# A graph network layer's last stage: the scaling on POOL, three of five rows added by DVE in PSUM

## What was changed

POOL gets the product of the sums with `n_scale`. The boundary ZP between the rows that PE adds and those that DVE adds moves from four rows to two, so that of PE's sums matmuls only the first 512 columns stay; DVE adds the other three rows (768 columns) into PSUM instead of adding one row into SBUF. ACT makes three normed rows and DVE two (NA). The mean and the squared mean of the rows are held in PSUM (bank CS).

```diff
             row_sum = sb("row_sum", [P, RT, RJ])
             row_sq = sb("row_sq", [P, RT, RJ])
-            row_mean = sb("row_mean", [P, RT, RJ])
...
-            ZP = (RJ - 1) * F
-            NA = 4
+            ZP = 2 * F
+            NA = 3
...
             def _(dve):
-                def scale(c, slot, turn):
-
-                    if not in_res(c):
-                        dve.wait_ge(t_again[slot], (turn - RES // RT) * 16 + 16)
-                    t = kept(c, slot).rearrange("p (j f) -> p j f", f=F)
-                    dve.tensor_tensor(t, t, n_scale[:, :].unsqueeze(1).to_broadcast([P, RJ, F]), ALU.mult).then_inc(t_scaled, 1)
-
                 def relu_add(c, slot, between):
 
                     z = bank[:, XB[slot % 2]:XB[slot % 2] + 3, :].rearrange("p b n -> p (b n)")
                     dve.wait_ge(z_ready, c + 1)
-                    rest = kept(c, slot, slice(ZP, W))
-                    dve.tensor_tensor(rest, rest, z[:, ZP:W], ALU.add).then_inc(rest_ready, 1)
+                    dve.tensor_tensor(z[:, ZP:W], z[:, ZP:W], kept(c, slot, slice(ZP, W)), ALU.add).then_inc(rest_ready, 1)
                     for j in range(RJ):
-                        if j == RJ - 1:
+                        if j == ZP // F:
                             dve.wait_ge(rest_ready, c + 1)
-                        last = dve.scalar_tensor_tensor(out=kept(c, slot, row(j)), in0=z[:, row(j)] if j < RJ - 1 else rest,
+                        last = dve.scalar_tensor_tensor(out=kept(c, slot, row(j)), in0=z[:, row(j)],
                                                         scalar=0.0, in1=xr[:, slot % R, row(j)],
                                                         op0=ALU.max, op1=ALU.add, accum_out=row_sum[:, slot, j:j + 1])
...
+                def mean_at(slot):
+                    return bank[:, CS, slot * RJ:slot * RJ + RJ]
+
+                def square_at(slot):
+                    return bank[:, CS, (RT + slot) * RJ:(RT + slot) * RJ + RJ]
+
                 def variance_steps(c, slot):
-                    mean, var = row_mean[:, slot, :], row_var[:, slot, :]
+                    mean, var = mean_at(slot), square_at(slot)
...
-                        dve.tensor_tensor(var, mean, mean, ALU.mult).then_inc(small, 1)
+                        dve.scalar_tensor_tensor(out=var, in0=row_sum[:, slot, :], scalar=1.0 / F, in1=mean,
+                                                 op0=ALU.mult, op1=ALU.mult).then_inc(small, 1)
...
-                        dve.tensor_scalar(var, var, 0.0, EPS, ALU.max, ALU.add).then_inc(var_ready, 1)
+                        dve.tensor_scalar(row_var[:, slot, :], var, 0.0, EPS, ALU.max, ALU.add).then_inc(var_ready, 1)
...
-                    dve.scalar_tensor_tensor(out=row_shift[:, slot, :], in0=row_mean[:, slot, :], scalar=-1.0,
+                    dve.scalar_tensor_tensor(out=row_shift[:, slot, :], in0=mean_at(slot), scalar=-1.0,
                                              in1=row_rstd[:, slot, :], op0=ALU.mult, op1=ALU.mult).then_inc(coef, 1)
...
-                    if not (isinstance(c, int) and c == C - 1):
-                        scale(c + 1, (slot + 1) % RT, turn + (slot + 1) // RT)
...
-                sums_dve(dve, lambda: scale(0, 0, 0))
+                sums_dve(dve)
...
+            @block.gpsimd
+            def _(pool):
+                def scale(c, slot, turn):
+
+                    if not in_res(c):
+                        pool.wait_ge(t_again[slot], (turn - RES // RT) * 16 + 16)
+                        pass_waits(pool, "pool")
+                    t = kept(c, slot).rearrange("p (j f) -> p j f", f=F)
+                    pool.tensor_tensor(t, t, n_scale[:, :].unsqueeze(1).to_broadcast([P, RJ, F]), ALU.mult).then_inc(t_scaled, 1)
+
+                pool.wait_ge(bn2, 2)
+                chunks_in_order(pool, scale)
```

More of the change, by code:

```diff
@@ L1127, in sums_act, with sums_dve @@
                 bn_std(act, n_var[:, :], bn2_var, bn2_std)
-            def sums_dve(dve, scaled):
+            def sums_dve(dve):
                 dve.memset(shift_hl[:, :].bitcast(F32), 0.0)
@@ L1150, in sums_dve @@
                 bn_coefficients(dve, n_mean[:, :], n_var[:, :], gamma_row[:, :], beta_row[:, :],
-                                n_scale[:, :], n_shift[:, :], bn2, bn2_var, bn2_std, scaled)
+                                n_scale[:, :], n_shift[:, :], bn2, bn2_var, bn2_std)
                 def twice(t, r):
```

## What the kernel has to compute

```python
feat = concatenate([x[dst], x[src], edge_attr], axis=1)
h = silu(feat @ w_full1.T + b_full1) @ w_full2.T + b_full2
score = sigmoid(bn(h, gamma_int, beta_int))
m = silu(feat @ w_n1.T + b_n1) @ w_n2.T + b_n2
out = segment_sum(score * m, dst, num_segments=N)
# last stage: batch norm of the sums, residual, relu, residual, layer norm
y = relu(x + bn(out, gamma_bn, beta_bn))
return layernorm(x + y, axis=-1)
```

## The kernel as it stood

| | |
|---|---|
| median of three runs | 1104.0 us |
| the profiled execution's own time | 1100.77 us |
| its span | 1099.0 us |
| mean granted clock of TensorE | 0.945 of full speed |
| busy: PE, DVE, ACT, POOL | 960.9, 643.2, 593.2, 363.5 us |
| last stage | from about 881 us to the end |
| x load of a chunk, 640 KB | median 5.0 us from issue to landing |
| store of a chunk, 640 KB | median 6.0 us from issue to landing |

### Profiler output for the unedited kernel

The page is one execution under the profiler, slowest core; times in us unless marked ns, Lnnn a source line. Parts: engine busy times, 40 slices in busy tenths (PEclk is TensorE's granted clock), DMA queues, the critical chain, the costliest instruction groups (busy, mean ns, idle before and its releaser), DMA issues. The chain is left out here.

```text
span 1099.0 us, 16056 instructions
## 1 busy us (share of the span) xinstructions
PE 960.9 (87%) x4379; PEld 723.9 (66%) x4379; DVE 643.2 (59%) x1737; ACT 593.2 (54%) x1215; POOL 363.5 (33%) x356
## 2 busy tenths in 40 slices
PE   4999999999999999979998889889047799999884
PEld 3888888888888888768777777778025444444431
DVE  3355545554555555666556656566035688888665
ACT  3544444345544544445555555554048648888666
POOL 5645343544445342005455555557500000000000
PEclk8999999999999999989999988999568989999997
DMA  5867656877687766465666677764469738888995
GB/s 166 288 210 240 219 177 228 290 229 257 227 274 249 265 216 212 182 250 130 139 172 172 177 183 205 188 130 53 48 266 423 328 101 276 262 274 278 303 303 213
DMA packets 126247, 241.90 MB, mean 220 GB/s; under 512 B 11175, under 2 KB 88713, under 8 KB 123905
## 3 DMA queue, kind: packets, MB, share of 16 engines
q1 hardware_dynamic: 97104, 177.50, 48.4%
q0 software_dynamic: 23488, 38.42, 16.3%
q10 hardware_dynamic: 5616, 25.56, 5.6%
HBM read 143.79 MB, written 97.64 MB: 220 GB/s over the span
## 5 line engine op out<-in xcount | busy, mean ns | idle before, releaser
L408 POOL DMA_INDIRECT land<-in_x,cur x196 | 190.6, 973 | 75.9 <-issue 55.3
L446 POOL DMA_INDIRECT node_table<-sums,cur x98 | 160.5, 1638 | 150.4 <-DMA node_table<-sums,cur 98.1
L632 DVE TENSOR_TENSOR xa_lo<-bank,xa_hi 128x512 fp32r<-128x512 f32 (+1 forms) x78 | 52.0, 667 | 81.6 <-ACT xa_hi L467 81.6
L1230 PE MATMUL bank<-xr,ident 128*128 128x512 f32 (+1 forms) x234 | 96.3, 549 | 3.5 <-DMA xr<-in_x 3.5
L467 ACT ACTIVATE xa_hi<-bank 128x512 fp32r<-128x512 f32 (+1 forms) x78 | 45.3, 581 | 97.3 <-PE bank L847 97.3
L632 DVE TENSOR_TENSOR xb_lo<-bank,xb_hi 128x512 fp32r<-128x512 f32 x72 | 49.8, 691 | 77.5 <-ACT x L472 77.5
L847 PE MATMUL bank<-ident,land 128*128 128x128 f32 x588 | 89.6, 275 | 5.5 <-DMA land<-in_x,cur 4.9
L847 PEld LDWEIGHTS bank<-ident,land 128*128 128x128 f32 x588 | 74.1, 142 | 25.8 <-issue 4.7
L1388 ACT ACTIVATE ob<-res,row_shift,row_rstd 128x256 f32 (+1 forms) x154 | 79.5, 587 | 20.2 <-DVE row_shift L1300 19.5
L1169 PE MATMUL bank<-ob,ones_r 128*128 128x256 f32 x156 | 47.5, 442 | 48.9 <-ACT ob L1123 48.9
L1235 PE MATMUL bank<-res,ident 128*128 (+1 forms) x156 | 76.1, 611 | 11.8 <-DVE res L1251 11.8
(11 more groups left out here) (168 smaller groups left out, 2503.4 us busy)
## 6 DMA issues: line engine op xcount, KB each, us to landing
res<-node_table SPq DMA_DIRECT2D x48, 640.0 KB, 7.5
node_table<-zero SPq DMA_DIRECT2D x25, 1024.0 KB, 11.4
xr<-in_x SPq DMA_DIRECT2D x39, 640.0 KB, 5.0
out_rows<-ob ACTq DMA_DIRECT2D x39, 640.0 KB, 6.0
x_turned<-x SPq DMA_DIRECT2D x24, 768.0 KB, 3.7
x<-x_turned SPq DMA_DIRECT2D x24, 768.0 KB, 5.3
unit_dram<-units SPq DMA_DIRECT2D x9, 1536.0 KB, 5.1
units<-unit_dram SPq DMA_DIRECT2D x9, 1536.0 KB, 6.9
```

What stands on the lines that cost most here:

```text
L408: pool.indirect_dma_start(out=land[0:r, slot, kind, t, :], out_offset=None, in_=x, in_offset=bass.IndirectOffsetOnAxis(ap=cur[0:r, slot, k ...
L446: pool.indirect_dma_start(out=table, out_offset=bass.IndirectOffsetOnAxis(ap=cur2[0:r, slot, t:t + 1], axis=0), in_=sums[0:r, slot, t, :], ...
L632: dve.tensor_tensor(to[1][:, k, 0:n], bank[:, TURN + k % 2, 0:n], to[0][:, k, 0:n].bitcast(F32), ALU.subtract).then_inc(lo_ready, 1)
L1230: pe.matmul(bank[:, b, 0:n], ident[:, :], xr[:, slot % R, at:at + n], start=True, stop=False)
```

## A guess before measuring

PE was taken to bound 30 of 39 chunks before the change, with DMA close to the limit after it. Gains of 15 us (resident) and 4 us (streamed) made 19 us, 1104 to 1085 us, range 1075 to 1097.

## Timing with the edit

Change in run time: +3.2%.

The changed kernel took 1138.2 us, the median of four runs (1133.7 to 1141.5), against 1103.1 us before: a ratio of 1.032, with a 95% interval of 1.028 to 1.036. It is 35 us slower, where 19 us faster had been forecast. The profiled execution took 1141.53 us with a span of 1139.8 us.

What follows compares the result with a forecast made beforehand.

Steps and rivals of the forecast that it cites:

- below the others and free to run ahead: POOL's 1280-column product in the last stage, estimated at 2.9 us per chunk, less than the other engines need.
- DVE's 3.9 us per chunk: Last stage: DVE's 4.2 us loses the scaling, 1.45, gains 0.54 for the add and 0.4 for a norm row, plus waits.
- The strongest case for slower: POOL's product needs 4 ns a column or more and becomes the bound, about 1115 us; slower had chance 0.07.
- PE lost half of its matmuls with the sums: Last stage: PE loses one 512-wide identity product, two records of 0.47 us, going from 4.83 to 3.9 us per chunk.
- The 768-column add: DVE's add in each last-stage chunk grows from 256 to 768 columns, 0.42 to 0.96 us.
- The 15 us: Gain on 30 resident chunks of the last stage, 0.5 us each, at 4.3 us per chunk instead of 4.83.
- the x load: Loop of three chunks in the last stage: landing 5.0 us or more, matmuls 3.9, DVE about 3.2.
- The streamed chunks: Last nine chunks: DVE no longer blocked by the load, but near the DMA limit; gain 0.5 x 8 = 4 us.

## Review

### Why the prediction was wrong

**The main cause.** The changed kernel is 35 us slower because POOL's products make DVE stop. As soon as the scale vector (`n_scale`) exists, POOL sends the products of the 30 resident chunks, whose sums are in SBUF already, back to back, 2.95 us each, for 88 us. DVE instructions with two tensor inputs in SBUF that were sent in that time, and tensor-scalar and cast instructions from SBUF to SBUF (40 x 1 tensor-scalars and the reciprocals excepted, which kept their 0.15 to 0.19 us), waited for a product to end. Thirteen of them stand in the setup ahead of the first chunk (the shift vector and the 40 leftover rows), and that stretch went from 9.9 to 39.7 us. Two stand in each chunk, the norm rows, and the first seven chunk periods took 49.7 us instead of 33.6. Together this is 46 us lost; the faster chunks after the burst gave back 10 us. Shown by experiment: with POOL's products started later, beside DVE instructions that read PSUM, and no instruction that computes changed, the kernel took 1091.4 us instead of 1138.2. With the scaling back on DVE and everything else of the change kept it took 1107.4 us. With the scaling alone moved to POOL it took 1169.3 us, in one run.

Which DVE instructions waited and which did not agrees with the Trainium skill, page "SBUF — State Buffer", section "Who interferes with whom": DVE with two SBUF inputs, or in a two-port mode, shares a port pair with GpSimd (POOL here), and one blocks the other for a whole instruction. Here the thirteen setup instructions took 2.3 to 3.2 us each, their own 0.15 to 0.7 us included, beside products of 2.95 us, and ten of them took 0.7 to 0.9 us beside products of 0.72 us. One norm row beside those short products took 53.7 us, far longer than one POOL instruction; there the measurement decides.

**The step that failed.** The prediction added up each engine's work per chunk as if engines only meet through semaphores, and called POOL's product "below the others and free to run ahead". Running ahead was the harm: it put the resident chunks' part of POOL's work beside the setup and the first chunks. DVE's 3.9 us per chunk left out about 4.7 us of waiting per chunk in the burst (5.4 us for two norm rows instead of 0.73), and the setup, from which the change only takes two products away, had no term at all and grew by 29.9 us.

**The strongest case for slower** that the prediction named was POOL at 4 ns a column, as a bound of 5.1 us per chunk. The product took 2.95 us, 2.3 ns a column, close to the estimate of 2.9; POOL as a supplier was not what cost the time. That the kernel became slower was so by a mechanism that this case did not name.

**What held.** PE lost half of its matmuls with the sums. The 768-column add took 0.96 us. After the burst a chunk took 3.97 us on DVE where nothing else waited, against the 3.9 forecast, and with POOL held back the resident chunks averaged 4.38 us, against 4.3. The 15 us that were forecast for them were 14.8 in that run (127.0 us from the first chunk to the last resident one, against 141.8 before). That the x load adds waits to some chunks held too: PE waited 9.3 us for it there, in 13 waits.

**The streamed chunks**, the nine whose sums are loaded again, were to give 4 us, because DVE no longer stands behind the load. They gave nothing: 55.7 us in the changed kernel against 55.6 before, and 55.1 with POOL held back. The main cause acts here too: each product starts when its load lands, beside DVE's norm rows, and eight rows waited 19.6 us in all in the changed kernel, and four rows 9.4 us with POOL held back. The granted clock was 0.89 of full speed there, against 1.00 before, and DMA moved 307 GB/s against 290. With half of the waiting gone the stretch became only 0.6 us shorter, so the waiting alone does not explain it; what holds these nine chunks was not isolated. With the main loss taken away the kernel came to 1091.4 us, not the 1085 forecast. Its last stage was 16.6 us shorter than before (204.1 against 220.7 us), against the 19 forecast; the stages ahead of it took 4.4 us more in that execution, with their code unchanged.

### What to carry to other kernels

Before work goes to POOL, list the DVE instructions that will run beside it, with the memory of each tensor input: here those with two SBUF inputs, and tensor-scalar and cast instructions from SBUF to SBUF, waited for POOL's instruction, and small ones (2.2 to 2.8 us for 40 x 1 and 128 x 5 elements) nearly as long as large ones (up to 3.2 us). POOL's work then needs a place in time (here a wait on a semaphore that DVE raises just before its PSUM work), not the earliest start; or the DVE operands go to PSUM, which kept 128 x 5 steps at 0.16 us where SBUF operands made them 2.2 to 2.6 us. The idle time of an engine in a profile is no measure of what it can take over: look also at the code ahead of the loop, which the diff leaves alone.

### What the runs showed of the hardware

- Short POOL instructions sent back to back are not a safe way out. Five of 256 columns (0.72 us) instead of one of 1280 cut the waits in the setup from about 2.6 to 0.4 us, but then one norm row of DVE took 53.7 us; before it DVE had sent no affected instruction for 10 us. It ended at 955.1 us, while POOL went on without a pause until 985.1 us, and the 13 norm rows after it within the burst took at most 0.96 us. With a wait for completion between POOL's instructions the longest norm row was 0.95 us. So such waits are enough to keep DVE's waits short, but a pause of POOL is not the only thing that lets DVE in; what decides it is not shown. The Trainium skill, page "GPSIMD Engine Reference", section "Instruction dispatch", says that consecutive Pool instructions are no barrier between the eight cores, so that one core may start the next while others still work on the last; no run here can show the single cores.
- With a wait for completion between POOL instructions of 256 columns the gap between two was 0.18 us at the shortest and 0.26 us at the median.
- While DVE was held in the setup of the changed kernel, PE was busy 0.2 us from 904 to 914 us and not at all from 914 to 924 us, and its granted clock in the second of these stretches was 0.50 of full speed, the 1.2 GHz level. From 924 to 934 us the mean was still 0.57, and the third chunk's add waited 3.7 us for PE; how much of that wait is the clock was not isolated.
